# Second projection of the second mixture of experts: from plain float32 products to three fp32r passes

### Which function is being tuned?

```python
x = L0_attn_hidden_states                       # (4, 256, 256)
...
h = _layernorm(x, axis=-1) * (1 + cb) + sb
x = x + gb * _L1_ffn_ref(h, ...)

def _L1_ffn_ref(x, router_w, router_bias, ...):
    H, F, E, K = (256, 128, 16, 4)
    h = x.reshape(-1, orig_shape[-1])           # 1024 tokens
    scores = jax.nn.sigmoid(h @ router_w.T)
    choice = scores + router_bias[None, :]
    _, topk_idx = jax.lax.top_k(choice, K)
    ...
    g = jnp.einsum('th,efh->tef', h, expert_gate_w)
    u = jnp.einsum('th,efh->tef', h, expert_up_w)
    a = jax.nn.silu(g) * u
    routed = jnp.einsum('tef,te,ehf->th', a, comb, expert_down_w)
    shared = jax.nn.silu(h @ shared_gate_w.T) * (h @ shared_up_w.T) @ shared_down_w.T
    return (routed + shared).reshape(orig_shape)
```

### What was edited?

The second projection takes its operands as fp32r pairs. ScalarE rounds the product (`a_r[:, th, 0]`) and the turned down weights (`dn_t[..., 0, :]`), VectorE takes the rests (`a_rest` and a second subtraction in `weights_lo`), and `down` makes three fp32r matmuls of each float32 one. `sums` is cut in two, and VectorE takes the rest of unit `u` between the additions of the results of unit `u - 1`. The product no longer waits for the `down` of two units before, but for the rest of two units before, and the copy to `a_r` waits for that `down`. The pairs lie in `halves`, which the stage before has left.

```diff
--- before.py
+++ after.py
@@ -1799,7 +1799,8 @@
         takeh = carver(halves, HALVES)
         r_t = takeh(2, KD, E1)
         gu_t = takeh(2, 2, 4, F1)
-        dn_t = take(2, D)
+        dn_t = takeh(2, 2, D)
+        a_r = takeh(2, 2, 512)
         s_sb = take(2, 512)
         a_sb = take(2, 512)
         lg1_t = s_sb.rearrange("p a b -> p (a b)")[0:E1, :]
@@ -1808,11 +1809,11 @@
         m8 = take(NT, 8)
         i8 = take(NT, 8).bitcast(U32)
         i8f = take(NT, 8)
-        names = ("ld_r act_sc dve_rt dve_comb pe_wg act_wg pe_wd act_wd pe_up act_s dve_a pe_dn "
-                 "out_a out_d pool_fin dve_x ld_out dve_wg").split()
+        names = ("ld_r act_sc dve_rt dve_comb pe_wg act_wg pe_wd pe_up act_s dve_a pe_dn "
+                 "out_a out_d pool_fin dve_x ld_out dve_wg act_ah dve_al").split()
         g_ = {n: sem("e_" + n) for n in names}
-        (ld_r, act_sc, dve_rt1, dve_comb1, pe_wg, act_wg, pe_wd, act_wd, pe_up1, act_s1, dve_a1,
-         pe_dn1, act_y1, dve_y1, pool_fin, dve_x1, st_out, dve_wg) = (g_[n] for n in names)
+        (ld_r, act_sc, dve_rt1, dve_comb1, pe_wg, act_wg, pe_wd, pe_up1, act_s1, dve_a1,
+         pe_dn1, act_y1, dve_y1, pool_fin, dve_x1, st_out, dve_wg, act_ah, dve_al) = (g_[n] for n in names)
 
         order = [E1] + list(range(EARLY, E1)) + list(range(EARLY))
         NE = len(order)
@@ -1858,8 +1859,7 @@
                     e = order[n]
                     pe.wait_ge(ld_w1, late_all if e < EARLY else early)
                     if n:
-                        pe.wait_ge(dve_wg, n)
-                        pe.wait_ge(act_wd, n)
+                        pe.wait_ge(dve_wg, 2 * n)
                     for s_ in range(2):
                         for k in range(KD):
                             last = nc.tensor.transpose(bank[0][:, (2 * s_ + k) * P:(2 * s_ + k + 1) * P],
@@ -1871,7 +1871,7 @@
 
                 def up(n, th):
                     u = 2 * n + th
-                    pe.wait_ge(dve_wg, n + 1)
+                    pe.wait_ge(dve_wg, 2 * n + 1)
                     if u >= 2:
                         pe.wait_ge(dve_a1, u - 1)
                     if u == 1:
@@ -1885,17 +1885,17 @@
 
                 def down(n, th):
                     u = 2 * n + th
-                    pe.wait_ge(dve_a1, u + 1)
-                    pe.wait_ge(act_wd, n + 1)
+                    pe.wait_ge(dve_al, u + 1)
+                    pe.wait_ge(dve_wg, 2 * n + 2)
                     for pr in range(2):
                         v = 2 * u + pr
                         if v >= 2:
                             w = v - 2
                             pe.wait_ge(*((act_y1, w + 1) if w < 4 else (dve_y1, 2 * (w - 4) + 2)))
                         for q_ in range(2):
-                            last = nc.tensor.matmul(bank[6 + pr][:, q_ * D:(q_ + 1) * D],
-                                                    a_sb[:, th, (2 * pr + q_) * P:(2 * pr + q_ + 1) * P], dn_t[:, n % 2, :],
-                                                    start=True, stop=True)
+                            tok = slice((2 * pr + q_) * P, (2 * pr + q_ + 1) * P)
+                            last = mm3(bank[6 + pr][:, q_ * D:(q_ + 1) * D], (a_r[:, th, 0, tok], a_r[:, th, 1, tok]),
+                                       (dn_t[:, n % 2, 0, :], dn_t[:, n % 2, 1, :]), True, True)
                         last.then_inc(pe_dn1, 1)
 
                 weights(0)
@@ -1940,7 +1940,7 @@
                     act.wait_ge(pe_wd, n + 1)
                     if n >= 2:
                         act.wait_ge(pe_dn1, 4 * (n - 1))
-                    nc.scalar.copy(dn_t[:, n % 2], bank[1][:, 0:D]).then_inc(act_wd, 1)
+                    nc.scalar.copy(dn_t[:, n % 2, 0], bank[1][:, 0:D]).then_inc(act_wg, 1)
 
                 norm_act(act, 3)
                 weights(0)
@@ -1962,6 +1962,10 @@
                         nc.scalar.activation(s_sb[:, th], bank[2 + th][:, :], ACT.Silu).then_inc(act_s1, 1)
                         if th == 0 and n + 1 < NE:
                             weights(n + 1)
+                        act.wait_ge(dve_a1, u + 1)
+                        if u >= 2:
+                            act.wait_ge(pe_dn1, 2 * (u - 1))
+                        nc.scalar.copy(a_r[:, th, 0], a_sb[:, th]).then_inc(act_ah, 1)
                     if n == 0:
                         for v in range(4):
                             act.wait_ge(pe_dn1, v + 1)
@@ -1978,38 +1982,49 @@
                 norm_dve_lo(dve, 3, bank[2:4])
 
                 def weights_lo(n):
-                    dve.wait_ge(act_wg, n + 1)
+                    dve.wait_ge(act_wg, 2 * n + 1)
                     if n >= 2:
                         dve.wait_ge(pe_up1, 2 * (n - 1))
                     nc.vector.tensor_tensor(gu_t[:, n % 2, 1].rearrange("p a b -> p (a b)"), bank[0][:, :],
                                             gu_t[:, n % 2, 0].rearrange("p a b -> p (a b)").bitcast(F32),
                                             ALU.subtract).then_inc(dve_wg, 1)
+                    dve.wait_ge(act_wg, 2 * n + 2)
+                    if n >= 2:
+                        dve.wait_ge(pe_dn1, 4 * (n - 1))
+                    nc.vector.tensor_tensor(dn_t[:, n % 2, 1], bank[1][:, 0:D], dn_t[:, n % 2, 0].bitcast(F32),
+                                            ALU.subtract).then_inc(dve_wg, 1)
 
                 def product(u):
                     th = u % 2
                     dve.wait_ge(act_s1, u + 1)
                     if u >= 2:
-                        dve.wait_ge(pe_dn1, 2 * (u - 1))
+                        dve.wait_ge(dve_al, u - 1)
                     nc.vector.tensor_tensor(a_sb[:, th], bank[4 + th][:, :], s_sb[:, th], ALU.mult).then_inc(dve_a1, 1)
 
-                def sums(u):
+                def a_rest(u):
+                    th = u % 2
+                    dve.wait_ge(act_ah, u + 1)
+                    nc.vector.tensor_tensor(a_r[:, th, 1], a_sb[:, th], a_r[:, th, 0].bitcast(F32),
+                                            ALU.subtract).then_inc(dve_al, 1)
+
+                def sums(u, pr):
                     n, th = u // 2, u % 2
-                    e = order[n]
-                    for pr in range(2):
-                        v = 2 * u + pr
-                        dve.wait_ge(pe_dn1, v + 1)
-                        for q_ in range(2):
-                            t = 4 * th + 2 * pr + q_
-                            if n >= 2:
-                                dve.wait_ge(dve_y1, NT * (n - 2) + t + 1)
-                            nc.vector.scalar_tensor_tensor(out=y_acc[:, t, :], in0=bank[6 + pr][:, q_ * D:(q_ + 1) * D],
-                                                           scalar=comb[:, t, e:e + 1], in1=y_acc[:, t, :],
-                                                           op0=ALU.mult, op1=ALU.add).then_inc(dve_y1, 1)
+                    e, v = order[n], 2 * u + pr
+                    dve.wait_ge(pe_dn1, v + 1)
+                    for q_ in range(2):
+                        t = 4 * th + 2 * pr + q_
+                        if n >= 2:
+                            dve.wait_ge(dve_y1, NT * (n - 2) + t + 1)
+                        nc.vector.scalar_tensor_tensor(out=y_acc[:, t, :], in0=bank[6 + pr][:, q_ * D:(q_ + 1) * D],
+                                                       scalar=comb[:, t, e:e + 1], in1=y_acc[:, t, :],
+                                                       op0=ALU.mult, op1=ALU.add).then_inc(dve_y1, 1)
 
                 weights_lo(0)
                 product(0)
+                a_rest(0)
                 weights_lo(1)
                 product(1)
+                a_rest(1)
 
                 dve.wait_ge(ld_r, 32)
                 dve.wait_ge(act_sc, 1)
@@ -2031,10 +2046,14 @@
                 for u in range(2, 2 * NE):
                     product(u)
                     if u >= 3:
-                        sums(u - 1)
+                        sums(u - 1, 0)
+                    a_rest(u)
+                    if u >= 3:
+                        sums(u - 1, 1)
                     if u % 2 == 0 and u // 2 + 1 < NE:
                         weights_lo(u // 2 + 1)
-                sums(2 * NE - 1)
+                sums(2 * NE - 1, 0)
+                sums(2 * NE - 1, 1)
                 for t in range(NT):
                     dve.wait_ge(pool_fin, t + 1)
                     nc.vector.tensor_tensor(x[:, t, :], x[:, t, :], y_acc[:, t, :], ALU.add).then_inc(dve_x1, 1)
```

### What did one profiled run look like?

How to read it: one execution, slowest core, us unless ns; L and a number is a source line. 1 busy time by engine, 2 the same in 40 slices (tenths; PEclk the granted TensorE clock), 3 DMA queues, 4 the chain that set the end, 5 groups by cost and what they waited for, 6 DMA issues and landing times. The chain is left out here.

```text
span 1206.4 us, 18971 instructions
## 1 busy us (share of the span) xinstructions
PE 1032.3 (86%) x6813; PEld 856.3 (71%) x6813; DVE 767.1 (64%) x1678; ACT 662.5 (55%) x1212; POOL 375.3 (31%) x337
## 2 busy tenths in 40 slices
PE   4468999999999999999999838694188997999997
PEld 1357887878878788788888625584176885788885
DVE  3886768676776768676776563011667996455555
ACT  3247686777777776777767533131247785322221
POOL 4413434435353363634535360503510001000002
PEclk9679999999999999999999959897588998899999
DMA  7220102001020020100000072272400002400001
GB/s 280 88 84 5 49 6 65 6 5 65 7 64 7 4 66 6 41 30 4 24 4 6 1 193 76 100 205 79 127 35 1 2 2 79 123 1 1 1 1 36
DMA packets 57368, 59.60 MB, mean 49 GB/s; under 512 B 5416, under 2 KB 49164, under 8 KB 57275
## 3 DMA queue, kind: packets, MB, share of 16 engines
q1 hardware_dynamic: 55739, 54.32, 14.9%
q0 software_dynamic: 1536, 4.07, 1.1%
HBM read 50.06 MB, written 8.44 MB: 48 GB/s over the span
## 5 line engine op out<-in xcount | busy, mean ns | idle before, releaser
L196 PE MATMUL bank<-hT_hi,halves 128*128 128x256 f32 (+3 forms) x820 | 272.4, 332 | 17.0 <-DVEq L867 9.9
L862 DVE SCALAR_TENSOR_TENSOR arena<-bank,arena 128x255 f32<-128x255 f32 (+2 forms) x576 | 232.7, 474 | 73.5 <-ACT arena L728 73.5
L197 PE MATMUL bank<-hT_lo,halves 128*128 128x256 f32 (+3 forms) x820 | 252.2, 308 | 0.0
L198 PE MATMUL bank<-hT_hi,halves 128*128 128x256 f32 (+3 forms) x820 | 252.1, 307 | 0.0
L196 PEld LDWEIGHTS bank<-hT_hi,halves 128*128 128x128 f32 (+2 forms) x820 | 153.9, 188 | 39.5 <-issue 18.1
L748 ACT ACTIVATE bank<-bank 128x512 f32<-128x512 f32 x192 | 108.5, 582 | 106.7 <-PE bank L624 106.2
L197 PEld LDWEIGHTS bank<-hT_lo,halves 128*128 128x128 f32 (+2 forms) x820 | 154.0, 188 | 11.3 <-issue 1.6
L198 PEld LDWEIGHTS bank<-hT_hi,halves 128*128 128x128 f32 (+2 forms) x820 | 153.6, 187 | 10.9 <-issue 2.3
L876 DVE TENSOR_TENSOR arena<-bank,arena 128x512 f32<-128x512 f32 x192 | 126.5, 687 | 23.7 <-ACT bank L748 16.3
L728 ACT ACTIVATE arena<-bank,arena 128x256 f32<-128x256 f32 x192 | 98.3, 564 | 56.3 <-PE bank L198 56.3
L653 PE MATMUL bank<-arena 128*128 128x256 f32 x512 | 123.0, 384 | 6.4 <-POOL arena L820 6.4
(11 more groups left out here) (268 smaller groups left out, 1843.0 us busy)
## 6 DMA issues: line engine op xcount, KB each, us to landing
arena<-in_L_attn_Wx SPq DMA_DIRECT2D x8, 512.0 KB, 3.7
arena<-in_L_attn_Wz SPq DMA_DIRECT2D x8, 512.0 KB, 4.9
arena<-in_L_attn_Wout SPq DMA_DIRECT2D x8, 512.0 KB, 4.1
mod<-mod_rows SPq DMA_DIRECT2D x4, 1024.0 KB, 5.3
arena<-in_L_wmod SPq DMA_DIRECT2D x2, 1536.0 KB, 10.3
arena<-in_L_ffn_w_gate SPq DMA_DIRECT2D x8, 352.0 KB
arena<-in_L_ffn_w_up SPq DMA_DIRECT2D x8, 352.0 KB
arena<-in_L_ffn_w_down SPq DMA_DIRECT2D x8, 352.0 KB
```

The costliest lines, as they stand in the source:

```text
L196: nc.tensor.matmul(out, left[0], right[0], start=first, stop=False)
L197: nc.tensor.matmul(out, left[0], right[1], start=False, stop=False)
L198: return nc.tensor.matmul(out, left[1], right[0], start=False, stop=last)
L862: nc.vector.scalar_tensor_tensor(out=acc[:, p_, m % 2, sh:], in0=pair_of(i, p_)[:, (m % 2) * S:(m % 2 + 1) * S - sh], scalar=conv_w[:, ct, ...
```

### What were the times without the change?

| | |
|---|---|
| time, median of 3 runs | 1212.87 us (1211.25 to 1213.95) |
| the profiled execution | 1208.2 us, its span 1206.4 us |
| TensorE matmuls busy | 1032.3 us, 86% of the span |
| VectorE busy | 767.1 us, 64% |
| ScalarE busy | 662.5 us, 55% |
| GpSimd busy | 375.3 us, 31% |
| mean granted TensorE clock | 0.935 of full speed |
| from 1040 to 1190 us | TensorE busy 150.0 of 150.0 us, granted clock 1.00 |
| from 1190 us to the end | TensorE 7.76, VectorE 10.67, GpSimd 6.06 of 16.40 us |

### Faster or slower?

About level: a run takes 0.47% less time than it did.

The changed kernel takes 1206.36 us in the median of 17 runs (1199.28 to 1212.28), the kernel before 1211.91 us in 17 runs (1206.77 to 1216.84). The ratio is 0.9953, 95% interval 0.9933 to 0.9973: about 5.7 us less, somewhere between 3.3 and 8.1. The profiled execution's span is 1202.4 us against 1206.4.

A forecast was written before the change was run, and what follows sets the result against it. TensorE was taken as the bound from 1040 to 1190 us, always busy at full clock. 1212.9 - 9.6 (shorter passes) + 2.1 (one stall at the start) = 1205.4 us, range 1202.5 to 1209.5.

The forecast's parts named there:

- The price of the passes: Second projection: twelve fp32r passes 0.118 us apart take 1.41 to 1.43 us instead of 1.71, saving about 0.28 us per half.
- How many halves count: Last stage: the saving of about 0.28 us comes in each of 34 token halves, 9.6 us in all.
- The copy and the rest in the shadow: Between the projections: ScalarE's copy (0.60 us) and VectorE's subtraction (0.69 us) fit, about half a microsecond spare in every expert.
- The strongest rival: Every half: rests take 1.6 us, not 0.69, overrunning by about 0.4 us, 14 us; kernel about 1219 us; slower given 0.07.
- The wait behind the routing: Start of the stage: the third product comes 1.4 us later, so TensorE stalls about 2.1 us, once.
- The end: Tail of the kernel: should not move, since GpSimd's multiplications of the sums fill it; no time added.

### Why was the prediction right, and where its sum was off?

The forecast was 7.5 us less, 1205.4 us in a range of 1202.5 to 1209.5; measured were 1206.36 us and a ratio of 0.9953 (0.9933 to 0.9973), some 5.7 us less. That the time came within 1.0 us is partly luck: the forecast started from 1212.9 us, the median of three runs, and over 17 runs the kernel before took 1211.91. The gain was forecast 1.8 us too large. The kernel became faster because the second projection is a shorter piece of TensorE's work, in a stage whose steady part has nothing but TensorE to set the pace. The second projection of one half of the tokens takes 1.43 us as twelve fp32r passes, where the float32 matmuls took 1.71, and the time per expert falls from 9.65 to 9.09 us. With the passes alone, without the copy and the rest of the product, the last stage (from the first turned logit to the end) took 164.10 us against 173.06 before. That is the main cause, 8.96 us; the changed kernel kept 4.2 to 5.6 us of it (168.86, 168.82 and 167.49 us in three executions).

**The price of the passes.** It was read from places where the kernel already ran fp32r passes with 256 columns, 0.118 us apart, and came out at 0.28 us saved per half of 512 tokens. That held exactly. The trace before has two records for a float32 matmul, 0.214 us apart, 0.43 us in all. The Trainium skill, FP8 and Floating Point Precision, TensorE Precision Notes, gives true FP32 four passes through the array. Estimated from that, four passes of 256 columns at the full 2.4 GHz take 4 x 256 / 2.4 = 427 ns; the trace agrees with 0.43 us.

**How many halves count.** The sum took 34 halves, 9.6 us (34 x 0.28 is 9.5). Two of them lie behind the last silu, where TensorE waits for other engines anyway (0.56 us before): with the passes alone, the time from the last silu to the end stayed at 12.28 us (12.29 before), and 32 x 0.28 = 8.96 us is what the stage gained. This term was 0.6 us too large.

**The copy and the rest in the shadow.** They were forecast to fit, with half a microsecond spare in each expert. They did: 0.68 us was spare in the half that was read. Without them the time per expert was 9.09 us as well. VectorE was forecast to be busy 7.2 us per expert; it was 6.7 (90.32 of 122 us). The strongest rival, rests of 1.6 us each because both inputs lie in SBUF, did not come about; a rest took 0.69 us, as forecast from VectorE's product of the same size.

**The wait behind the routing.** A stall of 2.1 us was forecast, since VectorE reaches the third product late and copy and rest follow it. TensorE stood for 1.83 us, and in the execution in which the clock held, the first silu of the third expert came 2.14 us later into the stage than with the passes alone. So this term was right. With the third product moved into the routing the wait was 0.28 us and the stage took 165.46 us.

**The clock after the wait.** This step was missing. The sum had the wait, but nothing for what TensorE's clock does after it. In two of three profiled executions of the changed kernel the clock went from 2.4 to 1.2 GHz after the wait of 1.8 us and stayed there for about 3.4 us of full work. The first silu of the third expert came 24.05 us into the stage with the fall and 22.50 without, so it cost 1.55 us. In the third execution, and in the kernel without the last rest, the same wait passed without a fall. In the four executions in which TensorE did not stand there that long (the kernel before, the third product moved into the routing, the wait filled with matmuls, the passes alone) it never fell at that place. Counted together with the wait for the last projection, the clock fell in six of nine cases with a wait of 1.8 to 1.9 us, and in none of seven with a shorter wait or none. Dense passes alone didn't bring it about: with them and without the wait it held through all 17 experts. The Trainium skill, TensorE: Matmul & The Clock Gate, Part 1, says that the monitor's window runs freely, so that one kernel shows different costs in different runs; the stage times of the three executions agree, 168.86, 168.82 and 167.49 us. That the free window decides it here is argued from the page, not shown.

**The end.** It was forecast that the tail would not move, since GpSimd's multiplications of the sums fill it. This step failed. From the last silu to the end it took 13.40 us in place of 12.29. GpSimd's eight multiplications ended about as soon after the last silu as before (8.06 us in place of 7.92), but what ends last is VectorE's chain, the last sums and then eight additions to `x`. The last sums now have to wait for a projection that waits for a rest, so six of the additions were left when GpSimd was done, where four were before. Without that one rest the end took 12.28 us. Part of the rise is that the last rest runs beside GpSimd: 1.11 us in place of 0.69. The Trainium skill, SBUF — State Buffer, "SBUF: two separate sides", says that a VectorE operation with two SBUF inputs and a GpSimd operation that reads SBUF lock each other out of a shared port pair; the trace agrees as far as it goes, 1.11 us with GpSimd at work and 0.69 without. In the one execution in which the clock held through the last passes with this rest in place (the kernel with the third product inside the routing) the end took 13.08 us, so about 0.3 us of the rise may come from the half clock there.

**The ledger** of the first profiled execution, in us of the last stage: -8.96 for the passes, +2.14 for the wait, +1.55 for the clock, +1.11 at the end, together -4.16; measured -4.20. In the execution without the fall behind the routing it is -5.6 (167.49 us), and the measured difference of whole times, 3.3 to 8.1 us, holds both. The forecast of 7.5 lacked the last two terms and counted two halves too many; that accounts for 1.1 + 0.6 us, and for 1.6 more where the clock falls behind the routing. How often the clock falls over many runs was not measured.

### What carries over to other kernels?

Here a matmul's price in another precision could be read from the spacing of matmuls of the same width elsewhere in the same trace, and it counted only in the units in which TensorE sets the pace. Two more hops (copy, rest) between producer and consumer were free in the steady pipeline, which has a unit of slack, and cost time where the pipeline had just been held up or had nothing left to hide behind, so look at the first unit after a serial step and at the last unit by themselves. A wait of TensorE can cost its own length and then nearly as much again: 1.8 us of waiting cost 1.55 us more in half clock in the executions in which it fell. Splitting the serial step made the stage 3.4 us shorter than in an execution with that fall and 2.0 us shorter than in one without, with no work left out.

### What did the runs show of the hardware?

- A wait of 1.8 us of TensorE in the midst of full work was followed by half clock for 3.4 us in two of the four executions with it, and by full clock in the other two. At the end of the kernel a wait of 1.79 or 1.80 us was followed by half clock within the next passes in four of five executions. In the seven cases with at most 0.86 us of waiting at these two places the clock held. The spacing of matmuls with 256 columns went from 0.119 to 0.21 us with the fall.
- VectorE's subtraction with both inputs in SBUF and an fp32r result took 0.69 us for 512 columns alone and 1.11 us beside GpSimd's multiplications. Its additions with both inputs in SBUF took 0.41 us for 256 columns alone and 0.94 us beside them.
- The start of the last stage moved between 1033.3 and 1042.0 us over eight profiled executions with nearly the same work ahead of it (what moves it stays open); single whole times of this kernel can't resolve a change of 5 us.
